# Recurrent cross-attention with a mixture-of-experts layer: context loaded in eight transfers, setup loads reordered into one queue

### What is the reference?

```python
def attend(h):
    q = h @ Wq.T
    scores = jnp.einsum('bc,bsc->bs', q, context)
    alpha = jax.nn.softmax(scores, axis=-1)
    ctx = jnp.einsum('bs,bsc->bc', alpha, context)
    return jnp.tanh(jnp.concatenate([ctx, h], axis=-1) @ Wout.T + b_out)

def step(carry, x_t):
    h, c, attn = carry
    inp = jnp.concatenate([x_t, attn], axis=-1)
    gates = inp @ W_ih.T + b_ih + h @ W_hh.T + b_hh
    i, f, g, o = jnp.split(gates, 4, axis=-1)
    c = sigmoid(f) * c + sigmoid(i) * tanh(g)
    h = sigmoid(o) * tanh(c)
    out = attn_out = attend(h)
    return (h, c, attn_out), out

x = x + scan(step)(layernorm(x))            # 128 steps
x = x + moe(layernorm(x))                   # 8 experts, 2 kept, gelu
```

### What was edited?

The context comes in eight transfers of 512 KB instead of four of 1 MB. Transfer n holds the four pairs of round n, which for each feature are two runs of four batch rows (2 KB each) instead of one run of 16, and round n waits for transfer n alone. All large loads are issued by SyncE in one queue: the two small weights, context 0 and 1, the constants (317 KB), the gate weights (832 KB), context 2, the two biases (256 KB each), context 3 and 4, a tile of x, context 5 to 7. The gate weights and the biases had been issued by ScalarE. The first transposition of x moves from before round 0 to before round 1, the centring of the weights from round 1 to round 2, the second transposition from round 2 to round 3, and the first input gates one round earlier. VectorE scales the gate weights after it has copied the values of round 0, and the centred weights and biases after round 1; before, it did both ahead of the copy of round 0.

```diff
--- before.py
+++ after.py
@@ -200,7 +200,8 @@
         s_kw = sem("kv_weights_loaded")
         s_bw = sem("biases_loaded")
         s_w = sem("weights_loaded")
-        s_ctx = [sem(f"context_loaded{n}") for n in range(4)]
+        s_cst = sem("constants_loaded")
+        s_ctx = [sem(f"context_loaded{n}") for n in range(8)]
         s_ew = sem("expert_weights_loaded")
         s_ms = sem("memsets_done")
         s_pm = sem("pool_memsets_done")
@@ -288,10 +289,26 @@
         def _(sp):
             sp.dma_start(wo[:, :], w_out).then_inc(s_kw, 16)
             sp.dma_start(wq[:, :], w_q).then_inc(s_kw, 16)
-            sp.dma_start(cst[:, :], consts).then_inc(s_kw, 16)
-            for n in range(4):
-                part = slice(n * B // 4, (n + 1) * B // 4)
-                sp.dma_start(ctxT[:, part, :], ctx_dup[:, part, :]).then_inc(s_ctx[n], 16)
+
+            def load_context(n):
+
+                g, c = divmod(4 * n, NC)
+                to = ctxT[:, g * NB:(g + 1) * NB, :].rearrange("p (f c) s -> p f c s", f=2)[:, :, c:c + 4, :]
+                of = ctx_dup[:, g * NB:(g + 1) * NB, :].rearrange("p (f c) s -> p f c s", f=2)[:, :, c:c + 4, :]
+                sp.dma_start(to, of).then_inc(s_ctx[n], 16)
+
+            for n in range(2):
+                load_context(n)
+            sp.dma_start(cst[:, :], consts).then_inc(s_cst, 16)
+            sp.dma_start(wf[:, :, :], w_gates).then_inc(s_w, 16)
+            load_context(2)
+            sp.dma_start(bi[:, :, :], b_ih[0:1, :, :].to_broadcast([128, 4, 128])).then_inc(s_bw, 16)
+            sp.dma_start(bh[:, :, :], b_hh[0:1, :, :].to_broadcast([128, 4, 128])).then_inc(s_bw, 16)
+            for n in range(3, 5):
+                load_context(n)
+            sp.dma_start(xa[1][:, :], x_tb[128:256, :]).then_inc(s_xa[1], 16)
+            for n in range(5, 8):
+                load_context(n)
             sp.dma_start(xb[:, :], x_tb[0:128, :]).then_inc(s_xb, 16)
             sp.dma_start(ew[:, :, :], expert_w).then_inc(s_ew, 16)
             sp.dma_start(eb[:, :], expert_b).then_inc(s_ew, 16)
@@ -318,7 +335,6 @@
                                  x_dram[n % 2, :, 128 * q:128 * q + 128].rearrange("(u b) h -> b u h", b=NB))\
                         .then_inc(s_xg[n % 2], 16)
 
-            load_xa(1)
             load_xa(2)
             for n in range(2):
                 for half in range(2):
@@ -357,8 +373,8 @@
             pool.wait_ge(s_pm, 2)
 
             def pack_tails(g):
-                for n in range(2):
-                    pool.wait_ge(s_ctx[2 * g + n], 16)
+                for n in range(4):
+                    pool.wait_ge(s_ctx[4 * g + n], 16)
                 pool.tensor_copy(ctx_tails[:, g * NC:(g + 1) * NC, :, :], pairs_of(g, 0, NC, SA, SB)).then_inc(s_ct2, 1)
 
             def rstd1(n):
@@ -416,11 +432,8 @@
         @block.scalar
         def _(act):
             act.dma_start(xa[0][:, :], x_tb[0:128, :]).then_inc(s_xa[0], 16)
-            act.dma_start(bi[:, :, :], b_ih[0:1, :, :].to_broadcast([128, 4, 128])).then_inc(s_bw, 16)
-            act.dma_start(bh[:, :, :], b_hh[0:1, :, :].to_broadcast([128, 4, 128])).then_inc(s_bw, 16)
             act.wait_ge(s_pm, 1)
             act.dma_start(bo[R:R + 1, :], b_out.rearrange("h one -> one h")).then_inc(s_bw, 16)
-            act.dma_start(wf[:, :, :], w_gates).then_inc(s_w, 16)
 
             def copy_xT(n):
                 act.wait_ge(s_xT, n + 1)
@@ -434,7 +447,7 @@
 
 
             for n in range(10):
-                if n in (0, 4, 8):
+                if n in (1, 4, 8):
                     copy_xT(n // 4)
                 act.wait_ge(s_kp, n + 1)
                 if n < 8:
@@ -556,26 +569,29 @@
             ln1_stats(0)
             ln1_mean_var(0)
 
-
-            dve.wait_ge(s_w, 16)
-            for blk in range(4, 12):
-                dve.tensor_scalar(wg[:, blk // 4, :, SLOT[blk % 4], :], wf[:, blk, :].rearrange("p (q h) -> p q h", q=J),
-                                  WEIGHT_FACTORS[blk], None, ALU.mult)
-            dve.tensor_scalar(wh[:, :], wf[:, 12, :], 0.5, None, ALU.mult).then_inc(s_ws, 1)
-            dve.wait_ge(s_wc, 1)
-            for blk in range(4):
-                dve.tensor_scalar(wg[:, 0, :, SLOT[blk], :],
-                                  ps_xg[:, 128 * blk:128 * blk + 128].rearrange("p (q h) -> p q h", q=J),
-                                  WEIGHT_FACTORS[blk], None, ALU.mult).then_inc(s_wx, 1)
-
-
-            dve.wait_ge(s_bw, 48)
-            dve.tensor_tensor(bi[:, :, :], bi[:, :, :], bh[:, :, :], ALU.add).then_inc(s_b, 1)
-            dve.wait_ge(s_b, 1)
-            for m in range(4):
-                dve.tensor_scalar(bias[:, :, SLOT[m], :], bi[:, m, :].rearrange("p (q h) -> p q h", q=J),
-                                  1.0 if m == 2 else 0.5, None, ALU.mult).then_inc(s_b, 1)
-            dve.wait_ge(s_b, 5)
+            def scale_weights():
+
+                dve.wait_ge(s_w, 16)
+                for blk in range(4, 12):
+                    dve.tensor_scalar(wg[:, blk // 4, :, SLOT[blk % 4], :], wf[:, blk, :].rearrange("p (q h) -> p q h", q=J),
+                                      WEIGHT_FACTORS[blk], None, ALU.mult)
+                dve.tensor_scalar(wh[:, :], wf[:, 12, :], 0.5, None, ALU.mult).then_inc(s_ws, 1)
+
+            def scale_x_weights():
+                dve.wait_ge(s_wc, 1)
+                for blk in range(4):
+                    dve.tensor_scalar(wg[:, 0, :, SLOT[blk], :],
+                                      ps_xg[:, 128 * blk:128 * blk + 128].rearrange("p (q h) -> p q h", q=J),
+                                      WEIGHT_FACTORS[blk], None, ALU.mult).then_inc(s_wx, 1)
+
+
+                dve.wait_ge(s_bw, 48)
+                dve.tensor_tensor(bi[:, :, :], bi[:, :, :], bh[:, :, :], ALU.add).then_inc(s_b, 1)
+                dve.wait_ge(s_b, 1)
+                for m in range(4):
+                    dve.tensor_scalar(bias[:, :, SLOT[m], :], bi[:, m, :].rearrange("p (q h) -> p q h", q=J),
+                                      1.0 if m == 2 else 0.5, None, ALU.mult).then_inc(s_b, 1)
+                dve.wait_ge(s_b, 5)
 
 
             for n in range(10):
@@ -586,13 +602,17 @@
                 else:
                     dve.tensor_copy(tails[:, J * (n - 8):J * (n - 7), :].rearrange("p q c -> p (q c)"),
                                     bank[2 + n % 2][:, :]).then_inc(s_vc, 1)
+                if n == 0:
+                    scale_weights()
+                if n == 1:
+                    scale_x_weights()
                 if n == 2:
                     ln1_stats(1)
                     ln1_mean_var(1)
-                if n in (4, 5):
-                    scale_x_gates(0, n - 4)
-                if n in (7, 8):
-                    scale_x_gates(1, n - 7)
+                if n in (3, 4):
+                    scale_x_gates(0, n - 3)
+                if n in (6, 7):
+                    scale_x_gates(1, n - 6)
             ln1_stats(2)
             ln1_mean_var(2)
 
@@ -760,7 +780,7 @@
         @block.tensor
         def _(pe):
             mm = pe.matmul
-            pe.wait_ge(s_kw, 48)
+            pe.wait_ge(s_kw, 32)
 
             def transpose_x(n):
                 pe.wait_ge(s_xa[n % 2], 16 * (n // 2 + 1))
@@ -780,27 +800,27 @@
                    skip_group_check=True).then_inc(s_xp, 1)
 
 
-            transpose_x(0)
             for n in range(10):
-                if n in (2, 7):
-                    transpose_x(1 if n == 2 else 2)
                 if n == 1:
+                    pe.wait_ge(s_cst, 16)
+                    transpose_x(0)
+                if n in (3, 7):
+                    transpose_x(n // 3)
+                if n == 2:
                     pe.wait_ge(s_w, 16)
                     mm(ps_xg, center, wf[:, 0:4, :].rearrange("p m h -> p (m h)"), start=True, stop=True).then_inc(s_wc, 1)
-                if n == 5:
+                if n == 4:
                     pe.wait_ge(s_wx, 4)
                     x_gate_rows(0, 0)
-                if n == 6:
+                if n == 5:
                     x_gate_rows(0, 1)
+                if n == 7:
+                    x_gate_rows(1, 0)
                 if n == 8:
-                    x_gate_rows(1, 0)
-                if n == 9:
                     x_gate_rows(1, 1)
                 g, c = divmod(4 * n, NC) if n < 8 else (n - 8, 0)
                 if n < 8:
-                    if n % 4 == 0:
-                        for part in range(2):
-                            pe.wait_ge(s_ctx[2 * g + part], 16)
+                    pe.wait_ge(s_ctx[n], 16)
                     of_keys, width = pairs_of(g, c, 4, 0, SA), 8 * SA
                 else:
                     pe.wait_ge(s_ct2, g + 1)
```

### Where does the old version spend its time?

How to read it: one execution, slowest core, us unless ns; L and a number is a source line. 1 busy time by engine, 2 the same in 40 slices (tenths; PEclk the granted TensorE clock), 3 DMA queues, 4 the chain that set the end, 5 groups by cost and what they waited for, 6 DMA issues and landing times.

```text
span 1155.9 us, 71788 instructions
## 1 busy us (share of the span) xinstructions
PE 1100.6 (95%) x31688; PEld 794.3 (69%) x31688; DVE 768.4 (66%) x3540; ACT 532.2 (46%) x1933; POOL 235.0 (20%) x584
## 2 busy tenths in 40 slices
PE   5999999999999999999999999999999999989998
PEld 2677777777777777777777777777777777754443
DVE  3566666666666666666666666656666666669998
ACT  1344444444444444444444444444444444449887
POOL 1001111111011111110111111111111111029997
PEclk9999999999999999999999999999999999999999
DMA  6111111111111111111111111111111111101222
GB/s 236 56 49 45 50 46 47 45 50 46 47 46 49 43 51 45 50 43 50 45 45 48 45 49 50 43 45 44 51 48 45 50 48 45 31 24 55 74 74 73
DMA packets 80601, 61.52 MB, mean 53 GB/s; under 512 B 9249, under 2 KB 75042, under 8 KB 79778
## 3 DMA queue, kind: packets, MB, share of 16 engines
q1 hardware_dynamic: 79712, 55.49, 15.7%
q10 hardware_dynamic: 578, 1.44, 0.4%
HBM read 35.92 MB, written 20.97 MB: 49 GB/s over the span
## 4 chain that ended last, share of the span: by engine, by line
PE 75%; DVE 14%; ACT 6%; issue 4%; DMA 1%; SPq 0%; POOL 0%; DVEq 0%
PE bank L883 16%; PE bank L858 14%; PE bank L960 9%; PE bank L876 7%; PE bank L778 7%; PE bank L839 7%; PE bank L846 4%; ACT tg L457 3%; DVE aw L620 3%; ACT tc L470 3%; DVE terms L612 3%; PE bank L892 3%; DVE hT L627 2%; DVE h L624 2%; DVE tg L615 2%
## 5 line engine op out<-in xcount | busy, mean ns | idle before, releaser
L858 PE MATMUL bank<-keys,hT 128*8 128x154 f32 (+3 forms) x8192 | 336.1, 295 | 17.2 <-DVE hT L627 12.6
L883 PE MATMUL bank<-vals,aw 128*8 128x128 f32 (+3 forms) x8192 | 297.7, 273 | 1.5 <-issue 1.2
L858 PEld LDWEIGHTS bank<-keys,hT 128*8 128x8 f32 (+3 forms) x8192 | 186.9, 89 | 107.5 <-DVE hT L627 69.4
L883 PEld LDWEIGHTS bank<-vals,aw 128*8 128x8 f32 (+3 forms) x8192 | 201.8, 89 | 5.8 <-issue 4.0
L450 ACT ACTIVATE expo<-masked,neg_max 128x154 f32<-128x154 f32 x256 | 108.8, 425 | 199.8 <-DVE neg_max L607 199.8
L612 DVE SCALAR_TENSOR_TENSOR terms<-tg 128x64 f32<-128x64 f32 x256 | 57.6, 225 | 135.2 <-ACT tg L457 135.0
L474 ACT COPY vs<-bank 128x128 f32<-128x128 f32 x256 | 67.9, 265 | 152.8 <-PE bank L883 152.8
L631 DVE TENSOR_REDUCE den<-expo 128x1 f32<-128x154 f32 x256 | 79.0, 308 | 63.0 <-ACT expo L450 63.0
L381 POOL TENSOR_TENSOR zsum<-zsum,z 128x128 f32<-128x128 f32 x63 | 28.7, 455 | 421.1 <-DVE z L657 421.1
L876 PE MATMUL bank<-tails,aw 128*8 128x128 f32 x2048 | 104.0, 274 | 10.6 <-DVE aw L620 0.2
L960 PE MATMUL bank<-zT,ew 128*128 128x512 f32 (+2 forms) x260 | 113.5, 588 | 0.4 <-DVE acc L735 0.2
(11 more groups left out here) (103 smaller groups left out, 1728.2 us busy)
## 6 DMA issues: line engine op xcount, KB each, us to landing
x_gate_rows<-x_rows SPq DMA_DIRECT2D x128, 128.0 KB, 2.0
x_gates<-x_gate_rows SPq DMA_DIRECT2D x256, 64.0 KB, 2.1
ctx_attn<-in_ctx_dup SPq DMA_DIRECT2D x4, 1024.0 KB, 13.2
xb<-in_x_tbd SPq DMA_DIRECT2D x64, 64.0 KB, 2.9
xo<-in_x_tbd SPq DMA_DIRECT2D x16, 256.0 KB, 2.7
out<-res SPq DMA_DIRECT2D x16, 256.0 KB, 2.0
xa<-in_x_tbd SPq DMA_DIRECT2D x63, 64.0 KB, 2.8
wf<-in_w_gates ACTq DMA_DIRECT2D x1, 832.0 KB, 10.7
```

Of the source, the lines that this page charges most:

```text
L858: last = mm(ps_row[g][rows_of(j, width), :], pair_of(hT[g], j * NP + i, i), keys[:, g * J * NP + j * NP + i, :], start=(i == NP - 1), stop ...
L883: last = mm(ps_val[g][rows_of(j, width), :], pair_of(aw[g], j * NP + i, i), vals[:, g * J * NP + j * NP + i, :], start=False, stop=(i == 0 ...
```

### How long did it take before?

| what | value |
|---|---|
| time, median of 3 runs | 1158.39 us (1156.64 to 1160.64) |
| the profiled execution's own time | 1157.72 us |
| its span in the trace | 1155.9 us |
| TensorE (PE) busy | 1100.6 us, 95% of the span |
| VectorE (DVE) busy | 768.4 us, 66% |
| ScalarE (ACT) busy | 532.2 us, 46% |
| PE busy in the first 15 us | 0.57 us |
| PE busy from 15 to 40 us | 25.0 us |
| DMA busy share, 5 to 20 us | 1.00 |

### What was expected?

The setup was taken as bound first by the context's DMA, then by 26 us of TensorE work. Removing 9 us and adding perhaps 0.5 us of stalls, the rest unchanged, gave 1149.5 us, 8 times in 10 between 1146.5 and 1153.

### Did it help?

About level: a run takes 0.23% less time than it did.

The changed kernel takes 1156.49 us (median of 20 runs, 1152.75 to 1159.77); the kernel before, in 20 runs beside it, takes 1159.49 us. The ratio is 0.9977 with a 95% interval of 0.9967 to 0.9987: faster by 0.23%, about 2.7 us, where 9 us were forecast. The profiled execution of the changed kernel has a span of 1154.6 us.

The account below looks back on a forecast made before the run.

Parts of the forecast that it names:

- the term for stalls, 0.5 us: In the setup, TensorE's added waits between rounds after the earlier start: perhaps 0.5 us, set against 9 us removed.
- First product at about 6 us, 9 us earlier: Setup: TensorE's first product starts once 0.72 MB has landed, at about 6 us, 9 us earlier.
- Later contexts at 420 GB/s, context 3 near 14 us, in all 0.5 us of stalls: Setup rounds: 512 KB takes 1.25 us at 420 GB/s, rounds about 2 us; context 3 lands near 14 us; stalls perhaps 0.5 us.
- The start-up at half speed is paid in either kernel alike: First round on TensorE: 3.96 us, matmuls at half speed, 2.05 us against 1.02 later; paid in either kernel.
- VectorE's scaling and the way of the gates through DRAM: Setup: VectorE's scaling, 1.4 and 2.2 us, fits between rounds; the first input gates keep some 10 us through DRAM.
- The other side, 2 KB runs or one queue staying at 200 GB/s: Setup loads: 2 KB runs in one queue keep 200 GB/s, context 7 lands near 32 us, about 1161 us; slower 0.02.

### Why was the prediction wrong?

It was forecast that the change would save about 9 us (1149.5 us, 1146.5 to 1153), and it saved 2.7 us (ratio 0.9977, interval 0.9967 to 0.9987). The direction held, and so did the mechanism of an earlier start; the term for stalls, 0.5 us, was mis-sized: the pause took 4.43 us, and half speed behind it 2.4 us more. Below, h is the first transposed state of the recurrence, the mark of the end of the setup.

**Main cause.** Each bias load reads one 2 KB row of DRAM 128 times. The change puts these two loads (512 KB of traffic) into the one queue ahead of contexts 3 to 7 and of the second tile of x. While they are moved, the rate falls from about 400 GB/s to between 164 and 280 (11.4 to 16.8 us), and some DMA engines fall 4.6 us behind others: the 128 packets of the tile of x start between 15.0 and 19.6 us. So TensorE, which was ready for round 3 at 15.7 us, waited for this tile until 20.16 us. With nothing changed but the source of the biases, 128 different rows with the same contents, the rate stayed at 366 to 413 GB/s, the tile's packets started between 14.6 and 16.0 us, h came at 35.42 us instead of 41.36 (1.0 of these 5.9 us is a shorter slow start of TensorE), and the ratio was 0.9927 (0.9902 to 0.9952) instead of 0.9977.

**First product at about 6 us, 9 us earlier: right.** It starts at 5.80 us against 14.91.

**Later contexts at 420 GB/s, context 3 near 14 us, in all 0.5 us of stalls: wrong, and this is the step that failed.** Context 3 landed near 18.7 us, the tile of x at 20.1 us, and the pause was 4.43 us. The rate of the filled queue was applied to all bytes alike. The profile before held the warning: the slices with 195 to 301 GB/s from 3.6 to 6.6 us were those in which the biases were in flight. The forecast read them as the start of the queues; with the biases laid out in 128 rows the kernel before had 322 GB/s or more from 4.2 to 18.6 us. By the Trainium skill ("DMA: Bandwidth & Descriptors", section "Why a DMA increments its semaphore by 16 and not by 1") a transfer runs on up to 16 DMA engines that finish independently, and only the full count means that all of it has landed. The trace agrees: half of the tile's packets had started by 16.5 us, and the wait ended at 20.16 us, with the slowest.

**The load that round 3 waits for: overlooked.** The forecast looked at context 3, but round 3 begins with the transposition of the second tile of x, which stands behind context 4 in the queue. Even with the biases in 128 rows TensorE waited 1.84 us for that tile. With the tile moved ahead of context 2 alone, the biases as in the change, the pause was 1.74 us, now for context 3, and the ratio 0.995 (0.9929 to 0.9972).

**The start-up at half speed is paid in either kernel alike: wrong in size.** The changed kernel paid half speed twice. Behind the pause the granted clock was 0.50 (20 to 25 us), and the four operations that ran at it took 0.47, 1.92, 1.98 and 1.18 us, where the same ones at full speed take 0.33, 1.02, 1.09 and 0.70: 2.4 us. With the pause filled by six unused products round 3 ran at full speed and h came 2.85 us earlier, 0.4 of it because the tile of x landed earlier in that profile. The Trainium skill ("TensorE: Matmul & The Clock Gate", section "What's actually happening") has the clock at 1.2 GHz when TensorE has been idle and at 2.4 GHz when it has been busy. The trace agrees: 1.00 before the pause, 0.50 behind it, 0.98 between 25 and 30 us.

**The sum, mended.** 9.1 us of earlier start, less 4.4 us of pause, less 2.4 us of half speed, is 2.3 us; h is 2.25 us earlier (43.61 to 41.36 us), and the time fell by 2.7 us. With the biases in 128 rows and the tile of x ahead of context 2, h came at 33.57 us, 10.0 us earlier than before, with a ratio of 0.9906 (0.9888 to 0.9924): the forecast 9 us were there to be had. 8.8 us of the 10.0 are the earlier first product; most of the rest was not forecast, and no run explains it: TensorE's first stretch at half speed cost 1.2 us less there (the centring of the weights began 5.7 us after the first product, in the changed kernel 6.9). No other wait appeared: VectorE's scaling and the way of the gates through DRAM fitted between the rounds, as forecast.

**The other side, 2 KB runs or one queue staying at 200 GB/s: did not happen.** With 2 KB context runs in the one queue the rate was 366 to 413 GB/s once the repeated reads were gone. What the place in the queue did cost shows with the two biases issued by ScalarE at the start, still 128 reads of one row: the first product came 3.0 us later, at 8.80 us, but no pause followed, and h came at 37.15 us, ratio 0.995 (0.993 to 0.9969).

Not settled: why a pause of 1.84 us left the clock at 1.00 in one kernel (biases in 128 rows) and one of 1.74 us was followed by half speed in another (tile of x moved); why the first stretch at half speed was shorter in the two changed kernels with the biases in 128 rows; and why reading one row 128 times is slow. That it is the repetition of the source, and not bytes, run length or order, is what the run with 128 different rows shows.

### What carries over to other kernels?

When loads are put into one queue, price each by the rate it had itself: find the slices in which the rate was low and ask which transfer was in flight. A load that repeats one row of DRAM for every partition belongs laid out in full in DRAM, or perhaps behind everything that an engine will wait for (which no run tried), and the small tile that a round needs first belongs ahead of the large ones. An early start of TensorE is worth only what the pauses behind it leave of it, and a pause can be paid twice, by itself and by the clock after it.

### What did the runs show of the hardware?

- 2 KB packets from different rows took 84 ns as a rule. Of the 256 packets of the biases in the kernel before 104 took over 100 ns when they repeated one row, and 20 when they read 128 rows. Queues with 2 KB runs held 366 to 413 GB/s, with 8 KB runs mostly 410 to 440 GB/s: short runs cost some 8%. With repeated reads in the queue the changed kernel moved 164 to 280 GB/s.
- A slow transfer does not delay all 16 DMA engines alike: behind the biases the starts of one 64 KB transfer lay 4.6 us apart, with the biases in 128 rows 1.4 us.
- The granted clock can fall again where the setup passes into the recurrence: in two of the profiles (the pause filled; the biases issued by ScalarE) it was 0.50 at about 39 to 41 us, and the first 56 score products took 3.70 and 3.55 us. In the others it did not fall there.
